# Attention softmax of each head quad in two key spans with a running maximum, with late weight loads spread behind the shift transfers

## The edit

The eight blocks of a quad are split into two spans of four, the low half of the keys (4 blocks of 128) and the high half, in the order (quad, half) = (0,0), (1,0), (0,1), (1,1), (2,0), (2,1), (3,0), (3,1). The low span is shifted by the maximum of the low half alone, the high span by the maximum of both. Queries get two more shift rows, and keys get ones in the pair of rows of their half. A low span's partial output and its sum are copied out by VectorE, scaled by the exponential of the difference of the two shifts by GpSimd (`low_scale`; the factor's exponential by ScalarE), and added to the high span's before the division. The first shift's rows are made by GpSimd, turned by TensorE and copied by ScalarE. Four blocks' scores may start after the first 8 maxima; 11 maxima instead of 10 stand ahead of the first block. The last unit of keys is stacked by three copies of ScalarE and one of VectorE (before, two of each), one of ScalarE's behind the second exponential. The five loads of MLP weights go one by one, each behind a span's shift transfer, and GpSimd's multiplication of w_g2 by the gate (3.45 us before, at 140.20 us) stands behind the last shifts. The exponential's table load moves ahead, and some of the products of zeros go. The diff, cut to its core:

```diff
 MAXIMA = QD * OT * HALVES
-EARLY = 10
-CARRY = 5
-BLOCK_MAXIMA = (1, 1, 2, 3, 3, 2) + (2,) * 8 + (3, 2) * 3
-SHIFT_LAG = (1, 3, 3)
+EARLY = 11
+BLOCK_MAXIMA = (4, 4, 2, 5) + (2, 2, 3) * 5 + (3,)
+SHIFT_LAG = (1, 2) + (4,) * 6
 BLOCKS = NT
+HALF = BLOCKS // 2
+SPAN = ((0, 0), (1, 0), (0, 1), (1, 1), (2, 0), (2, 1), (3, 0), (3, 1))
+SPANS = len(SPAN)
+SPAN_MAXIMA = QD * OT
+LAST_SHIFT_AT = 21
 WARM_S5 = (25, 5)
 WARM_FIRST = 3
-WARM_KEYS = (7, 3, 8, 8)
+WARM_KEYS = (7, 3, 8, 2)
 WARM_TAIL = (2, 3, 2, 10, 4)
-WARM_ROWS = 9
 PV_LAG = 2
 PAIR = 2
 PROBS = 4
-OUT_AT = 4
 PART_AT = 22
 PROJ_AT = (24, 29)
 WG_AT = (22, 24)
...
         def plan_stream():
             blocks, done = [[]], 0
                 nonlocal done
                 for i in range(done, min(done + n, len(MAX_ORDER))):
                     blocks[-1].append(("max", i))
...
-                    if b == PART_AT:
-                        blocks[-1].append(("part", 0))
+            for b in range(SPANS * HALF):
+                blocks.append([])
+                add(BLOCK_MAXIMA[b] if b < len(BLOCK_MAXIMA) else 0)
+                if b >= HALF and b % HALF == HALF - 1:
+                    blocks[-1].append(("out", b // HALF - 1))
+                if b == LAST_SHIFT_AT:
+                    blocks[-1].append(("shift", SPANS - 1))
+                if b == PART_AT:
+                    blocks[-1].append(("part", 0))
             planned, last, pos, turn = [], {}, 0, 0
-            last_max = max(i for i, e in enumerate(e for entries in blocks for e in entries) if e[0] == "max")
+            last_of = max(i for i, e in enumerate(e for entries in blocks for e in entries) if e[0] == "max")
             for i, entries in enumerate(blocks):
                 planned.append([])
                 for kind, arg in entries:
-                    bank = (2, 3, 1)[turn % 3] if i == 0 else (6, 7, 4, 5)[turn % 4] if i == 1 else (6, 7, 5)[turn % 3] if pos <= last_max else 6
-                    turn += 1
+                    bank = (2, 3, 1)[pos % 3] if i == 0 else (6, 7)[turn % 2] if turn < 6 else (6, 7, 5)[turn % 3] if pos <= last_of else 6
+                    turn += i > 0
                     planned[-1].append((pos, kind, arg, bank, last.get(bank, -1)))
                     last[bank] = pos
...
+            late = ((w_g1[:, :, 0:HM], rows("L1_cond_w1_w")), (w_g1[:, :, HM:HM + REST], rows("L1_cond_w3_w")[:, :, FULL:HM]),
+                    (w_g3[:, :, :], rows("L1_cond_w3_w")[:, :, 0:FULL]),
+                    (w_g2[:, 0:MC - 1, :], A["L1_cond_w2_w"][0:FULL].rearrange("(k p) n -> p k n", p=P)),
+                    (w_g2[REST:2 * REST, MC - 1, :], A["L1_cond_w2_w"][FULL:HM]))
+            for k in range(1, SPANS):
+                m, half = SPAN[k]
+                sp.wait_ge(bank_used, STREAM_AT["shift", k] + 1)
+                for i in range(SHIFTS):
+                    row = SP_ROWS + SHIFTS * half + i
+                    dst = q_st[row:row + 1, QD * m:QD * (m + 1), :].rearrange("s h (t q) -> s (h t) q", q=P)
+                    d(dst, shiftT[QD * OT * i:QD * OT * (i + 1), :]).then_inc(shift_dma, 16)
+                if k <= len(late):
+                    d(*late[k - 1]).then_inc(ld_mlp, 16)
...
+            def turn_tail(u):
+                g.memset(slot_view(u % 2)[:, :, SLOTS, 0:SHIFTS], 0.0).then_inc(tails_turned, 1)
+                pool.wait_ge(tails_turned, u - OWN_AT - 1)
...
+            def shift_split(k):
+                (m, half), w = SPAN[k], QD * OT
+                if half == 0:
+                    pool.wait_ge(bank_used, STREAM_AT["max", last_max(k)] + 1)
+                    g.tensor_scalar(negm[:, k, :].rearrange("p (h t) -> p h t", h=QD), pmax[:, m, :, :, 0], -1.0, None, M).then_inc(low_max, 1)
+                    pool.wait_ge(low_max, m + 1)
+                else:
+                    pool.wait_ge(shift_max, m + 1)
+                g.tensor_copy(shifts[:, k, 0:w], negm[:, k, :]).then_inc(shift_high, 1)
+                pool.wait_ge(shift_high, k + 1)
+                g.tensor_tensor(out=shifts[:, k, w:2 * w], in0=negm[:, k, :], in1=shifts[:, k, 0:w], op=SU).then_inc(shift_done, 1)
+            def low_weights(m):
+                w = QD * OT
+                low, full = SPAN.index((m, 0)), SPAN.index((m, 1))
+                pool.wait_ge(shift_done, full + 1)
+                g.tensor_tensor(out=low_diff[:, m, :], in0=shifts[:, full, :], in1=shifts[:, low, :], op=SU).then_inc(low_diffs, 1)
+                pool.wait_ge(low_diffs, m + 1)
+                g.tensor_tensor(out=low_args[:, m, :], in0=low_diff[:, m, 0:w], in1=low_diff[:, m, w:2 * w], op=AD).then_inc(low_args_in, 1)
+            def low_scale(m):
+                pool.wait_ge(low_w_in, m + 1)
+                pool.wait_ge(bank_used, STREAM_AT["out", SPAN.index((m, 0))] + 1)
+                out = low_out_of(m)[:, :, :, 0:DH + 1]
+                by = low_w[:, m, :].rearrange("p (h t) -> p t h", h=QD).unsqueeze(3).to_broadcast([P, OT, QD, DH + 1])
+                g.tensor_tensor(out=out, in0=out, in1=by, op=M).then_inc(low_scaled, 1)
...
+            shift_split(1)
+            shift_split(2)
+            low_weights(0)
+            shift_split(3)
+            low_weights(1)
+            low_scale(0)
+            shift_split(4)
+            low_scale(1)
+            shift_split(5)
+            low_weights(2)
+            shift_split(6)
+            shift_split(7)
+            low_weights(3)
+            low_scale(2)
             all_stacked(pool)
             g.memset(w_g2[0:REST, MC - 1, :], 0.0).then_inc(pads_set, 1)
             pool.wait_ge(pads_set, 1)
             pool.wait_ge(ld_mlp, 16 * 5)
             gated(w_g2, 3, MC)
...
             def take_max(bank, pos, i):
                 m, hd, t, half = MAX_ORDER[i]
                 v.tensor_reduce(out=pmax[:, m, hd, t, half:half + 1], in_=bank, axis=AX.X, op=ALU.max).then_inc(bank_used, 1)
-                if i == LAST_MAX[m]:
+                if half == 1 and i == last_max(SPAN.index((m, 1))):
                     dve.wait_ge(bank_used, pos + 1)
...
+            def attn_out(bank, pos, k):
+                (m, half), summed = SPAN[k], slice(0, DH + 1)
+                pt, low = bank[:, 0:OWN].rearrange("p (t h d) -> p t h d", t=OT, h=QD), low_out_of(m)
+                if half == 0:
+                    v.tensor_copy(low[:, :, :, summed], pt[:, :, :, summed]).then_inc(bank_used, 1)
+                    return
+                if m > 0:
+                    dve.wait_ge(bank_used, STREAM_AT["out", SPAN.index((m - 1, 1))] + 1)
+                dve.wait_ge(low_scaled, m + 1)
+                v.tensor_tensor(out=low[:, :, :, summed], in0=pt[:, :, :, summed], in1=low[:, :, :, summed], op=AD).then_inc(low_summed, 1)
+                dve.wait_ge(low_summed, m + 1)
+                v.reciprocal(rden[:, :, :].unsqueeze(3), low[:, :, :, DH:DH + 1]).then_inc(astep, 1)
+                dve.wait_ge(astep, m + 1)
+                dst = attn[:, :, QD * DH * m:QD * DH * (m + 1)].rearrange("p t (h d) -> p t h d", h=QD)
+                v.tensor_tensor(out=dst, in0=low[:, :, :, 0:DH], in1=rden[:, :, :].unsqueeze(3).to_broadcast([P, OT, QD, DH]),
                                 op=M).then_inc(bank_used, 1)
...
                 dve.wait_ge(out_last, j + 1)
-                pt = last_out_bank(j).rearrange("p (h d) -> p h d", h=QD)
+                dve.wait_ge(low_scaled, NQ)
+                last, pt = last_out_bank(j).rearrange("p (h d) -> p h d", h=QD), low_out_of(NQ - 1)[:, j, :, :]
+                v.tensor_tensor(out=pt[:, :, 0:DH + 1], in0=last[:, :, 0:DH + 1], in1=pt[:, :, 0:DH + 1], op=AD).then_inc(low_summed, 1)
+                dve.wait_ge(low_summed, NQ + j)
                 v.reciprocal(rden[:, j, :].unsqueeze(2), pt[:, :, DH:DH + 1]).then_inc(astep, 1)
                 dve.wait_ge(astep, NQ + j)
                 v.tensor_tensor(out=attn[:, j, QD * DH * (NQ - 1):].rearrange("p (h d) -> p h d", h=QD), in0=pt[:, :, 0:DH],
...
-            rows = slice(SP_ROWS, ST_ROWS)
-            a.activation(q_st[rows, 0:QD // 2, :].rearrange("s h q -> s (h q)"), rows_bank(0)[rows, 0:BANK], ACT.Copy).then_inc(rows_in, 1)
+            query_in(1, 1)
+            act.wait_ge(low_rows_T, 1)
+            rows = slice(SP_ROWS, LOW_ROWS)
+            a.activation(q_st[rows, 0:QD, :].rearrange("s h q -> s (h q)"), T_BANK.bitcast(BF16)[rows, :], ACT.Copy).then_inc(low_rows_in, 1)
+            stack_in(0, 0, 1)
+            stack_in(1, 1, 2)
             def pv_copy(n):
-                act.wait_ge(pv_done, BLOCKS * (n + 1))
...
+            for b in range(SPANS * HALF):
+                act.wait_ge(st_ready, b + 1)
+                reach(act, pv_done, b - PROBS + 1)
+                a.activation(probs[:, b % PROBS, :], (P01, P23)[b % 2][:, :], ACT.Exp).then_inc(p_ready, 1)
+                k, t = divmod(b, HALF)
+                if b == 1:
+                    stack_in(0, 1, 3)
+                if k > 0 and t == PV_LAG - 1:
+                    pv_copy(k - 1)
```

(156 more changed lines are left out.)

153 lines of the change are left out of this document (41 added, 112 removed).

## The program it belongs to

```python
qkv = (_rms(x) * (1 + scale_msa) + shift_msa) @ qkv_w
q, k, v = split(qkv)                       # 16 heads of 16
q, k = _rope(_rms(q, lnq_w), _rms(k, lnk_w), pos)
scores = einsum('bhqd,bhkd->bhqk', q, k) / sqrt(16)
attn = softmax(scores, axis=-1)
x = x + gate_msa * (einsum('bhqk,bhkd->bhqd', attn, v) @ proj_w + proj_b)
h = _rms(x) * (1 + scale_mlp) + shift_mlp
x = x + gate_mlp * (silu(h @ w1_w) * (h @ w3_w) @ w2_w)
```

## Baseline

| quantity | value |
|---|---|
| time, median of 3 | 207.57 us |
| the profiled execution's own time / its span on the slowest core | 207.67 us / 205.9 us |
| granted TensorE clock, mean of each core | 0.999 to 1.000 |
| busy over the span: PE, VectorE, ScalarE, GpSimd | 191.4, 154.6, 117.3, 73.8 us |
| 128 to 134 us: PE, VectorE, ScalarE busy of 6 us | 5.25, 5.23, 1.70 |
| 140 to 150 us: PE, VectorE, ScalarE busy of 10 us | 9.66, 9.33, 5.97 |
| 150 to 160 us: the same | 9.89, 9.18, 7.03 |
| 170 to 180 us: the same | 9.94, 5.55, 8.37 |
| first and last maximum start | 113.0, 165.9 us |

### One profiled run, no edit

The page is one execution under the profiler, slowest core; times in us unless marked ns, Lnnn a source line. Parts: engine busy times, 40 slices in busy tenths (PEclk is TensorE's granted clock), DMA queues, the critical chain, the costliest instruction groups (busy, mean ns, idle before and its releaser), DMA issues.

```text
span 205.9 us, 3778 instructions; the slowest of 8 cores (205.0 to 205.9 us)
## 1 busy us (share of the span) xinstructions
PE 191.4 (93%) x1378; PEld 135.4 (66%) x1378; DVE 154.6 (75%) x368; ACT 117.3 (57%) x196; POOL 73.8 (36%) x112
## 2 busy tenths in 40 slices
PE   8997889799999999999997997979999999999994
PEld 2456678578999699699683744435455455544993
DVE  4989998856888568979897899999998959117121
ACT  6055964348618748734985676246585678863120
POOL 5128101568997757416825645006000000001000
DMA  4999995000000000064028046780000000000001
GB/s 84 279 310 301 319 296 188 23 0 0 2 5 0 0 3 0 0 120 87 0 47 158 5 86 118 166 255 3 1 3 0 0 3 1 3 0 2 3 0 51
DMA packets 19586, 15.04 MB, mean 73 GB/s; under 512 B 13488, under 2 KB 17008, under 8 KB 19568
## 3 DMA queue, kind: packets, MB, share of 16 engines
q1 hardware_dynamic: 19568, 14.80, 27.0%
HBM read 11.38 MB, written 0.26 MB: 57 GB/s over the span
## 4 chain that ended last, share of the span: by engine, by line
PE 47%; DVE 29%; issue 9%; POOL 6%; ACT 6%; DMA 1%; POOLq 0%; SPq 0%; DVEq 0%; ACTq 0%
DVE pmax L1258 7%; PE P L2029 6%; PE P L1721 5%; PE P L2016 5%; PE P L1974 4%; PE P L1803 3%; PE P L1816 3%; PE P L1788 3%; PE P L1775 3%; PE P L2159 2%; POOL nrm L606 2%; PE P L1711 2%; PE P L1833 2%; DVE s_buf L1171 2%; DVE bn L842 1%
## 5 line engine op out<-in xcount | busy, mean ns | idle before, releaser
L1258 DVE TENSOR_REDUCE pmax<-P 128x1 f32<-128x512 f32 x64 | 40.3, 681 | 3.4 <-PE P L1974 3.2
L1676 ACT ACTIVATE s_buf<-P 128x1024 f32<-128x1024 f32 x32 | 31.0, 1021 | 13.7 <-PE P L2016 13.7
L1721 PE MATMUL P<-zeros_bf 128*128 128x512 bf16 x97 | 27.3, 415 | 1.3 <-DVE zeros_bf L939 1.0
L1974 PE MATMUL P<-work,q_st 96*128 96x512 bf16 x64 | 20.5, 382 | 2.9 <-DVE pmax L1258 1.2
L1816 PE MATMUL P<-w_hi,h_hi 128*128 128x256 f32 x64 | 19.2, 299 | 0.0
L1487 ACT ACTIVATE s_buf<-P,small 128x256 f32<-128x256 f32 x32 | 13.4, 469 | 9.5 <-PE P L1788 5.2
L1721 PEld LDWEIGHTS P<-zeros_bf 128*128 128x128 bf16 x97 | 9.9, 106 | 13.1 <-issue 4.3
L1816 PE MATMUL P<-w_hi,h_lo 128*128 128x256 f32 x64 | 18.1, 283 | 0.0
L1816 PE MATMUL P<-w_lo,h_hi 128*128 128x256 f32 x64 | 18.1, 283 | 0.0
L2029 PE MATMUL P<-s_buf,v_all 128*32 128x256 f32 x256 | 17.1, 385 | 0.2 <-ACT s_buf L1676 0.2
L1495 ACT ACTIVATE h_hi<-s_buf 128x512 fp32r<-128x512 f32 x16 | 9.8, 628 | 12.5 <-PE P L1816 12.3
(11 more groups left out here) (257 smaller groups left out, 427.5 us busy)
## 6 DMA issues: line engine op xcount, KB each, us to landing
v_all<-in_L_cond_W SPq DMA_DIRECT2D x2, 1024.0 KB, 18.0
work<-in_L_cond_adaln_w SPq DMA_DIRECT2D x1, 1536.0 KB, 23.7
s_buf<-in_L_cond_w_w SPq DMA_DIRECT2D x2, 640.0 KB, 8.3
work<-in_L_cond_Wm SPq DMA_DIRECT2D x1, 768.0 KB, 10.3
w_qkv<-in_L_cond_qkv_w SPq DMA_DIRECT2D x1, 768.0 KB, 13.3
s_buf<-in_L_cond_w_w SPq DMA_DIRECT2D x1, 704.0 KB, 5.0
x_tok<-in_x SPq DMA_DIRECT2D x2, 256.0 KB, 5.1
work<-in_L_cond_Wm SPq DMA_DIRECT2D x1, 512.0 KB, 5.4
```

The lines of the kernel that those rows point to most:

```text
L1258: v.tensor_reduce(out=pmax[:, m, hd, t, half:half + 1], in_=bank, axis=AX.X, op=ALU.max).then_inc(bank_used, 1)
L1676: a.activation(probs[:, b % PROBS, :], (P01, P23)[b % 2][:, :], ACT.Exp).then_inc(p_ready, 1)
L1721: mm(bank, zeros_bf[:, :], zeros_bf[:, :].unsqueeze(1).to_broadcast([P, BANK // P, P]), start=True, stop=True)
L1974: return mm(bank, q_st[0:SP_ROWS, h, t * P:(t + 1) * P], k_st[0:SP_ROWS, h, half * BANK:(half + 1) * BANK], start=True, stop=True)
```

## Timing with the edit

New time over old: 1.0353, so slower.

The changed kernel takes 214.57 us (median of 4 runs, 214.52 to 216.0) against 207.56 us: the ratio is 1.0353 (95% interval 1.0310 to 1.0397), 7.0 us slower. The profiled execution took 214.52 us with spans of 210.3 to 212.7 us over the cores.

What follows compares the result with a forecast made beforehand. VectorE was taken to set the attention stage's pace, with TensorE nearly as full. Terms -0.6 - 0.5 + 0.4 - 0.8 + 0.5 gave -1.0 us, so 206.6 us, range 204.9 to 208.4.

Steps and rivals of the forecast that it cites:

- The early start is not a gain: Attention stage: exponentials start near 129 us, not 136.75, but VectorE paces the maxima; last one done at 166.0, 0.6 us earlier.
- VectorE's waiting: Stretch of the maxima: about 0.7 us of VectorE waiting for GpSimd's shift split behind the first two spans.
- small copies and sums: VectorE during the maxima: four negations, six shift copies and the extra partial-output copies and sums add about 3.4 us.
- The wait for the last shift goes: Attention stage: the change removes the wait for the last shift's transfer, -0.5 us.
- TensorE has slack in the last twelve blocks: 12 blocks after the last maximum: slack left by the first, crowded pairs takes back some small VectorE waits, -0.8 us.
- only one turned output more: 12 blocks after the last maximum: TensorE holds one transposed output more, +0.4 us.
- At the end a sum more: End: each of two halves gets one more VectorE sum ahead of its reciprocal, about 0.25 us each, +0.5 us.
- The way to the other side: Late spans: GpSimd's 3.45 us gate falls beside VectorE work, sums and scalings arrive late; 208.6 us, slower 0.24.

## Afterwards

### Why the prediction was wrong

The prediction was 206.6 us (204.9 to 208.4), 1.0 us faster than before; the kernel took 214.57 us, 7.0 us slower than before. Point by point:

- **The early start is not a gain, as the maxima wait for VectorE; the last one done 0.6 us earlier.** The reason held, the 0.6 us did not. The first exponential of the slowest core began at 129.00 us as forecast (before, 136.75). From there to the last maximum 37.0 us were forecast. Core 1, at the full clock over that stretch, took 38.4 us (128.16 to 166.57), and its last maximum was done 0.4 us later than on the same core before (166.18). The term mis-sized was VectorE's waiting, put at 0.7 us: over the stretch of the maxima on core 1 (128.80 to 166.57) it stood idle 3.5 us, and 2.0 us in the kernel before. Its small copies and sums, put at 3.4 us, added only 2.0.
- **The wait for the last shift goes, -0.5 us.** The wait went, but a dearer one came. The last shift's rows are turned by TensorE ahead of the scores of block 20, which stand behind this turning in its order, and so it waits 1.17 us behind the last maximum for a value that block 28 needs first. With that one turning moved two blocks on, and nothing else, the kernel took 213.06 us instead of 214.57, and cores at the full clock 207.7 us instead of 209.3.
- **TensorE has slack in the last twelve blocks, -0.8 us, and only one turned output more, +0.4.** This step failed in its sign. The number of outputs was right, their place was not read: each is turned right behind its span's last product with the values, ahead of the next pair of scores, one pair earlier than before, so these scores wait for an exponential, ScalarE's copy and the turning, and ScalarE then idles 1.03 us for the scores. A pair of blocks without it took 1.97 us, one with it 3.3; the kernel before had 2.2 to 2.5 us a pair from block 22 on. With the outputs one pair later the kernel took 213.18 us, and the one core at the full clock 207.7 us. From the last maximum to the end of its span core 1 took 43.7 us against 39.4 before, of which about 1.0 us is its late fall of the clock (210.3 us against 209.3 without one).
- **At the end a sum more, +0.5 us.** The sum is there (0.23 us each), but on the slowest cores from the last output's turning to the end of the span it is 23.38 us against 23.12: +0.3 us.
- **The clock.** The prediction had no term for it, and this is its largest single miss. The diff takes out 23 products of zeros (97 in the trace before, 74 after), and the prediction gave them no price at all. The granted clock was 1.00 through the attention blocks before; of the changed kernel it was 0.91 and 0.80 in the two stretches from 128 to 140 us and 0.83 from 170 to 180 us on the slowest core. In one execution the cores at the full clock took 209.3 and 209.4 us and the slowest 212.8. The kernel before without those products, and with nothing else changed, took 210.63 us against 207.51, with the clock down on every core of the profiled execution.
- **The way to the other side.** The forecast gave 208.6 us by GpSimd's gate beside VectorE. The contention is real. Core 1 of the changed kernel, the sum and the multiplication by the reciprocal for the third quad's output, and GpSimd's gate:

```profile
176.41 4.34 POOL L673 TENSOR_TENSOR s_buf<-s_buf,gate 128x1536 f32<-128x1536 f32 x1
...
177.96 0.30 DVE L1340 TENSOR_TENSOR s_buf<-P,s_buf 128x136 f32<-128x136 f32 x1 [0.53 <-PE P L2042]
...
178.53 2.36 DVE L1345 TENSOR_TENSOR attn<-s_buf,rden 128x128 f32<-128x128 f32 x1
```

The multiplication took 2.36 us beside the gate, and 0.29 otherwise. The Trainium skill, page "SBUF — State Buffer", section "Who interferes with whom", says that a VectorE instruction with two inputs in SBUF contends with a GpSimd instruction that reads SBUF; the trace agrees: the multiplication has both inputs in SBUF since the change, and the sum, with one of its inputs in PSUM, took 0.30 us beside the gate, as without it. But TensorE didn't wait for the multiplication in the changed kernel. In the one with later outputs it did, 0.39 us, and even there its next turning began 0.14 us behind ScalarE's copy, as in the changed kernel. So it isn't the cause of the 7 us.

**The main cause of the measured outcome** is twofold. At the full clock the new order costs about 3.9 us (spans of 209.3 against 205.4 us, the middle of the cores before), nearly all of it behind the last maximum, because TensorE's queue is held by two kinds of small turnings: the last shift's and the partial outputs'. Moved one at a time, each gave cores at the full clock 1.6 us back (207.7 against 209.3). On top of this come, by the estimate above, about 3.0 us of the lower clock on the slowest core, since 23 products of zeros are gone and the wait for the last shift has left a gap. With both turnings moved and ten products of zeros added behind maxima the clock was 1.000 on all cores and the kernel took 210.09 us, 4.5 of the 7.0 us less. The 2.4 us that are left are shown in part: about 1 us is the price of the ten products (11.2 us with them from the first scores to those of block 4, 10.2 without), the last output's round trip is still there (a pair of 3.3 us instead of 2.5), and 0.3 us is the sum at the end. That the three add up so is read from the traces and was not tried one by one. It wasn't tried either whether the late gate or the loads one by one cost anything.

The second fall hangs on the wait for the last shift: with this shift moved, and no product of zeros added, no core of eight had the fall near 168 us, while six of eight had it in the changed kernel, and five still had it with 30 products of zeros ahead of maxima. The first fall hangs on the missing products: with ten of them behind maxima, at other places than the 23 that went, no core had it, and the kernel before lost its full clock when it lost the 23. Each of these counts is of one profiled execution. Why some cores keep the full clock through the same order stays open.

### What to carry to other kernels

When a change brings an early start, ask which engine sets the rate behind it; if that engine's work stays, the start is worth nothing, and every new small instruction is placed into an in-order queue in which it can hold up much dearer ones. So read for each moved turning or copy who must have finished first, and put it where its input is long there, just ahead of its first use. And treat products that only keep TensorE busy as part of the schedule: before they are taken out, look at the granted clock and at the gaps that they filled, and when some are put in, count what they cost on a core at the full clock before you count what the clock gives back.

### What the runs showed of the hardware

- The clock fell although TensorE had no long pause: on the slowest core its longest idle time between 128 us and the early fall was 0.57 us (at 132.56), ahead of the late one 1.17 us. Core 1, in the same order and busy for the same 4.62 of 6 us from 128 to 134 us, kept 1.00 there.
- The slowest of the 8 cores sets the time, so a fall on one core can cost as much as one on all: with ten products of zeros behind maxima alone, six of eight cores kept 1.000 in the profiled execution, the slowest still took 213.4 us, and the kernel's median was 214.48 us, as without them (214.57).
- A product of zeros (one every 0.22 us when they stand in a row) costs about half of that where VectorE sets the pace: from the first scores to those of block 4, 13 of them ahead of maxima cost 1.7 us, 0.13 each, and 10 behind maxima 1.1 us, 0.11 each. All 30 ahead of maxima cost 4.0 to 5.0 us of the span at the full clock (213.3 to 214.3 against 209.3 us).
- VectorE's multiplication with both inputs in SBUF ended only when GpSimd's gate had: begun at 178.53 us it took 2.36 us (core 1), begun at 179.93 on core 5 only 0.69 us, and both ended about 0.15 us behind the gate; without the gate it takes 0.29 us. The sum with one input in PSUM ran beside the gate in 0.30 us. The gate itself took 4.35 us, 3.45 before.
